# The order of ScalarE's exponential and its copies of transposed probabilities, and the place of the last block's values

**Trace summary.** The page is one execution under the profiler, slowest core; times in us unless marked ns, Lnnn a source line. Parts: engine busy times, 40 slices in busy tenths (PEclk is TensorE's granted clock), DMA queues, the critical chain, the costliest instruction groups (busy, mean ns, idle before and its releaser), DMA issues.

```text
span 390.7 us, 13738 instructions
## 1 busy us (share of the span) xinstructions
PE 373.3 (96%) x5312; PEld 327.3 (84%) x5312; DVE 301.5 (77%) x814; ACT 218.5 (56%) x692; POOL 124.6 (32%) x262
## 2 busy tenths in 40 slices
PE   5999999999999999999999999999999999989984
PEld 4888788988888898988889889888888978878973
DVE  7367777687777788987878888787798888698872
ACT  1344646564646645566655566655664565664642
POOL 1312422321433424133315233341325241423313
PEclk9999999999999999999999999999999999999999
DMA  8732522121131122210123201111011101110111
GB/s 269 232 99 62 137 55 54 36 55 48 20 110 24 26 39 73 81 59 9 18 66 70 66 8 29 17 31 22 21 17 29 29 21 19 18 33 14 25 36 37
DMA packets 49338, 20.68 MB, mean 53 GB/s; under 512 B 41262, under 2 KB 45713, under 8 KB 49274
## 3 DMA queue, kind: packets, MB, share of 16 engines
q1 hardware_dynamic: 45530, 10.43, 12.7%
q10 hardware_dynamic: 3744, 9.38, 7.6%
HBM read 12.57 MB, written 2.41 MB: 38 GB/s over the span
## 4 chain that ended last, share of the span: by engine, by line
PE 86%; DVE 5%; ACT 3%; issue 2%; DMA 2%; POOL 1%; SPq 0%; POOLq 0%; ACTq 0%
PE ps L494 12%; PE ps L572 9%; PE ps L599 9%; PE ps L610 7%; PE ps L584 6%; PE ps L621 5%; PE ps L544 4%; PE ps L548 4%; PE ps L546 4%; PE ps L622 4%; PE ps L524 3%; PE ps L530 2%; PE ps L528 2%; PE ps L566 2%; PE ps L642 2%; PE ps L632 2%
## 5 line engine op out<-in xcount | busy, mean ns | idle before, releaser
L965 DVE TENSOR_REDUCE psum<-probs 113x12 f32<-113x588 f32 x64 | 48.6, 760 | 33.9 <-ACT probs L808 33.9
L822 ACT COPY pt<-ps 113x339 f32<-113x339 f32 x128 | 50.2, 445 | 33.4 <-PE ps L599 32.8
L939 DVE TENSOR_REDUCE mx<-ps 113x12 f32<-113x588 f32 x64 | 48.7, 761 | 17.1 <-PE ps L572 16.6
L494 PE MATMUL ps<-tokw,xs 128*128 128x192 f32 (+1 forms) x300 | 56.3, 336 | 4.4 <-DMA tokw<-in_tokw 4.1
L443 POOL TENSOR_SCALAR shift<-mv,rstd 128x1 f32<-128x1 f32 (+1 forms) x50 | 14.2, 283 | 141.6 <-ACT rstd L857 141.6
L432 POOL TENSOR_SCALAR kbd<-k,const 64x294 f32<-64x294 f32 x64 | 34.7, 552 | 73.2 <-ACT q L801 67.5
L494 PEld LDWEIGHTS ps<-tokw,xs 128*128 128x128 f32 (+1 forms) x300 | 48.9, 192 | 7.1 <-DMA xs<-in_x 4.7
L599 PE MATMUL ps<-const,probs 113*113 113x113 f32 x384 | 50.0, 266 | 4.6 <-DVE probs L974 4.0
L599 PEld LDWEIGHTS ps<-const,probs 113*113 113x113 f32 x384 | 44.3, 178 | 9.5 <-issue 8.0
L974 DVE TENSOR_TENSOR probs<-probs,rsum 113x588 f32<-113x588 f32 x64 | 50.1, 782 | 2.2
L946 DVE TENSOR_TENSOR probs<-ps,mx 113x588 f32<-113x588 f32 x64 | 49.4, 772 | 2.2
(11 more groups left out here) (93 smaller groups left out, 785.0 us busy)
## 6 DMA issues: line engine op xcount, KB each, us to landing
xs<-in_x ACTq DMA_DIRECT2D x22, 384.0 KB, 3.8
vbd<-vrow SPq DMA_DIRECT2D x160, 18.4 KB
out<-o SPq DMA_DIRECT2D x24, 96.0 KB, 1.8
xs<-in_x SPq DMA_DIRECT2D x2, 384.0 KB, 6.4
tokw<-in_tokw ACTq DMA_DIRECT2D x3, 192.0 KB, 3.6
w<-in_w SPq DMA_DIRECT2D x1, 472.5 KB, 4.2
xs<-in_x SPq DMA_DIRECT2D x3, 128.0 KB, 3.4
add<-in_add SPq DMA_DIRECT2D x1, 361.5 KB, 7.2
```

Of the source, the lines that this page charges most:

```text
L494: last = nc.tensor.matmul(ps[0:k, bank, 0:E], xs[:, b % XS, m, 0:k], tokw[:, m, :], start=(m == 0), stop=(m == KX - 1))
L822: nc.scalar.copy(pt[n % 2][:, 3 * half:3 * half + 3, :].rearrange("p g i -> p (g i)"), ps[0:PP, 2 + half, 0:3 * PP]).then_inc(pt_ready[hal ...
L939: nc.vector.tensor_reduce(mx[n % 2][:].rearrange("p (b h) -> p b h", b=2), score_view(n), AX.X, ALU.max).then_inc(mx_ready, 1)
L965: nc.vector.tensor_reduce(psum[:].rearrange("p (b h) -> p b h", b=2), probs_view(n), AX.X, ALU.add).then_inc(sum_ready, 1)
```

**Starting point.**

- median of 3 runs: 392.89 us (392.25 to 393.26)
- profiled execution: 392.47 us, its span 390.7 us
- granted TensorE clock: 0.998
- TensorE matmul busy: 373.3 us, 96% of the span
- VectorE busy: 301.5 us, 77%
- ScalarE busy: 218.5 us, 56%
- GpSimd busy: 124.6 us, 32%
- chain that ended last: TensorE 86%, VectorE 5%, ScalarE 3%, issue 2%, DMA 2%

**Computes.**

```python
h = patches(x) @ W.T                                       # (64, 49, 192)
q, k, v = split_heads(h @ w_attn + b_attn)
s = (q * 16 ** -0.5) @ k.T + (q * 16 ** -0.5) @ rel.T      # causal
h = layernorm(h + softmax(s) @ v @ w_proj + b_proj)
p = softmax(h @ Wg.T + bg); combine = top2(p)
hw = (h @ A + ba) * combine
q, k, v = split_heads(h @ Wqkv.T + bqkv + 2 * (hw @ Bm + combine @ bb))
h = layernorm(h + softmax(q @ k.T * 0.25) @ v @ Wproj.T + bproj)
```

**Modification.** In a slot that holds block products (embedding, first or second projection), has no transpose of a normalised block and comes after slot 0, ScalarE makes the exponential before it copies the transposed probabilities; this is so in 36 slots. The values of the last block of layer 2 are projected one slot later, behind the last scores and into PSUM bank 7, and the last scores wait for one block of values fewer; the filler matmuls wait for those values instead of the last routed block. In the slot of an urgent second projection the transposed normalised block goes to bank 5 instead of bank 4. Where the next slot transposes a normalised block and has no output projection, ScalarE computes the inverse deviation of layer 1 before it copies the attention output.

```diff
 def h1_bank(n):
+    if any(urgent(b) for b in qkv2s(n)):
+        return 5
     return 6 if turns(n) and not qkv2s(n) else 4
...
                         pe.wait_ge(L2.qk_ready, BLOCKS)
-                        pe.wait_ge(L2.v_rows, BLOCKS)
+                        pe.wait_ge(L2.v_rows, BLOCKS - 1)
...
             def keep_busy(count):
-                pe.wait_ge(hw_ready, BLOCKS)
+                pe.wait_ge(L2.v_rows, BLOCKS)
...
                     if n == LAST - 1:
                         scores(L2, attention(LAST)[1], LAST)
+                        project_v(L2, BLOCKS - 1, values2(BLOCKS - 1), (hw_ready, BLOCKS), 7)
                 for b in turns1(n):
                     if h1_bank(n) == 6:
                         bank6 = transpose_h1(b, 6, bank6)
+                    elif h1_bank(n) == 5:
+                        bank5 = transpose_h1(b, 5, bank5)
...
-                    bank5 = project_v(L2, b, values2(b), bank5)
+                    if b < BLOCKS - 1:
+                        bank5 = project_v(L2, b, values2(b), bank5)
...
-                if before:
+                copies_late = bool(len(turns(n)) + len(embeds(n)) + 2 * len(qkv2s(n)) >= 1 and not turns1(n) and n > 0)
+                if before and not copies_late:
                     take_pt(n - 1)
                 for b in turns1(n):
                     take_h1(b, h1_bank(n))
...
                 if layer and n < LAST:
                     exponent(n)
+                if before and copies_late:
+                    take_pt(n - 1)
...
-                    if urgent(b):
+                    if urgent(b) and b < BLOCKS - 1:
                         take_v(L2, b, 0, SLOT2)
...
+                if n == LAST - 1:
+                    take_v(L2, BLOCKS - 1, 0, SLOT2, 7)
+                norm_first = bool(turns1(n + 1) and not out1(n + 1) and not out2(n + 1))
+                if norm_first:
+                    for b in out1(n):
+                        inverse_deviation(L1, b)
                 if before:
                     take_y(n - 1, u)
...
-                for b in out1(n):
-                    inverse_deviation(L1, b)
+                if not norm_first:
+                    for b in out1(n):
+                        inverse_deviation(L1, b)
```

More of the change, by code:

```diff
@@ L577, in scores, with project_v @@
                 last.then_inc(scores_done, 1)
-            def project_v(L, b, parts, free):
+            def project_v(L, b, parts, free, bank=5):
                 k = tokens(b)
@@ L583, in project_v @@
                 for m, (src, w) in enumerate(parts):
-                    last = nc.tensor.matmul(ps[0:k, 5, 0:E], src[:, 0:k], w[:, V0:V0 + E],
+                    last = nc.tensor.matmul(ps[0:k, bank, 0:E], src[:, 0:k], w[:, V0:V0 + E],
                                             start=(m == 0), stop=(m == len(parts) - 1))
@@ L808, in exponent, with take_v @@
                 nc.scalar.activation(p, p, ACT.Exp).then_inc(exp_ready, 1)
-            def take_v(L, b, at, slot_of):
+            def take_v(L, b, at, slot_of, bank=5):
                 k = tokens(b)
@@ L814, in take_v @@
                     act.wait_ge(pv_done, slot_of[last_tile(b - VR)] + 1)
-                nc.scalar.copy(L.vrow[b % VR][0:k], ps[0:k, 5, at:at + E]).then_inc(L.v_rows, 1)
+                nc.scalar.copy(L.vrow[b % VR][0:k], ps[0:k, bank, at:at + E]).then_inc(L.v_rows, 1)
             def take_pt(n):
```

**Forecast.** The prediction took TensorE as the limit through the middle of the run. From 392.9 us it subtracted 1.2 (earlier exponential), 0.6 (fifth bank) and 0.8 (moved values), giving 390.3 us, range 388.2 to 392.5.

**Outcome.** The kernel now needs 0.78% less time.

The changed kernel takes 389.28 us (median of 20 runs, 388.44 to 391.96) against 392.79 us (20 runs, 391.87 to 396.35), 3.5 us less. The ratio is 0.9922, with a 95% interval of 0.9904 to 0.9940. The profiled execution of after has a span of 388.0 us, 2.7 us less than before, although the first weighting of values began at 27.93 us in it and at 27.03 us in that of before: the input loads at the start differ from one execution to the next. From the first weighting of values (the matmuls of L610 before, L612 after) to the last it is 355.27 us before and 351.70 us after, so 3.57 us are won behind the start.

The account below looks back on a forecast made before the run.

Parts of the forecast that it names:

- The sum of 2.6 us: Whole kernel: 1.2 us from the earlier exponential, 0.6 from the fifth bank, 0.8 from the moved last values.
- its largest term: Reordered slots before the tail: 1.2 us won by making the exponential ahead of the copies of transposed probabilities.
- the three things that the sum counted: Earlier exponential 1.2 us, transposed normalised block in the fifth bank 0.6 us, last block's values projected later 0.8 us.
- of the other 2.9 us I count 1.2 us as won: Transposes of probabilities waited 4.0 us for scaling, 1.1 in the tail; of the other 2.9, earlier exponentials win 1.2.
- about 0.9 us sooner: In one traced slot the exponential, begun at 148.14 us after subtraction ended at 147.17, could begin this much earlier.
- The copies do not starve the product: In that slot the copies end 0.5 to 0.7 us later, near 148.9, still before their product at 149.06.
- the forecast way to a slower kernel: Slots without output projection: copies wait for subtraction and exponential, weighting starves, 0.4 us in ten slots, 395.5 us; slower chance 0.10.
- The fifth bank: Near the end: it removes one matmul's 0.6 us wait for the copy of the normalised block.
- The last block's values: Near the end: moving them takes at least 0.87 us of matmuls from before the next scores; counted 0.8 us.
- where TensorE otherwise runs filler: Near the end: the moved value products were to land in time that TensorE otherwise spends on filler.
- TensorE as the limit: Middle of the run: matmuls cover 96% of the span, so earlier softmax pays only where TensorE stands still for it.

**Why the prediction was right about the time and wrong about what makes it.**

The measured 389.28 us lies in the forecast range, 388.2 to 392.5 us, and a gain was forecast as likeliest. The sum of 2.6 us was too small against 3.5, and its largest term stood on the wrong cause. That the time was met is in part luck: changed alone, the three things that the sum counted won 0.17, 0.39 and 0.62 us between the first and the last weighting of values, 1.2 us in all, and the other 2.2 us came only with the reordered inverse deviation, for which the sum had no term. (The remaining 0.27 us lie in two slots that differ as much between executions without an edit.)

**The main cause.** Of the 3.57 us that the profiled execution won between the first and the last weighting of values, 2.24 us lie behind five slots of the static schedule (17, 25, 33, 43, 51; a slot is the stretch in which one attention chain is worked), and they come from two reorderings of ScalarE: the exponential ahead of the copies of transposed probabilities, and the inverse deviation ahead of the copy of the attention output. Three of the five, with 1.56 us, need both; the other two, with 0.68 us, need the inverse deviation alone. With both orders changed in those five slots alone and nothing else, the kernel took 390.40 us against 392.49, and the five slots won 2.22 us. With the exponential alone in front, in all 36 slots, the five won 0.06 us; with the inverse deviation alone in front, 0.69 us. Where both are needed, the softmax held TensorE by 0.6 us at the transposes of the probabilities, and right behind them the transposes of the normalised block needed a norm that came almost as late. Taking the first wait away alone only moved it: TensorE's waiting for the scaling fell from 4.0 to 2.2 us, and its waiting for the norm rose from 1.1 to 3.0. In the other two the softmax was in time, and the norm alone held TensorE by 0.4 us.

**The step that failed: "of the other 2.9 us I count 1.2 us as won", credited to the earlier exponential.** These 2.9 us were TensorE's waits for scaled probabilities ahead of the tail. The waits that went were three of 0.6 us; two, 1.0 us in all, stayed. But the step asked only what the transposes of probabilities waited for, not what the next instruction of TensorE needed and when that would be there. With the exponential alone in front the five slots won 0.06 us and one other slot 0.11, in place of 1.2. The reordered inverse deviation, which makes the 1.8 us of waits worth anything and wins 0.34 us in each of two slots by itself, had no term in the sum at all, though TensorE's waits in the trace of before showed 1.1 us for the norm. The step also began from an exponential that could start "about 0.9 us sooner", counted from the end of the subtraction; in the slot that this was read from it came 0.66 us sooner, because ScalarE was busy with earlier copies until 147.45 us, after the subtraction's end at 147.17.

**The copies do not starve the product: right.** The forecast was that in one slot of the trace the delayed copies end near 148.9 us, ahead of the weighting product that needs them, at 149.06. On the clock of before they end at 148.84, and the product starts when it did. Up to slot 58 no slot became longer by more than 0.08 us, so the forecast way to a slower kernel, 0.4 us lost in ten slots, did not come about.

**The fifth bank, counted at 0.6 us: the mechanism was right, the size was not.** With the transposed normalised block in bank 5, TensorE's wait for its copy goes, and with the bank changed alone the slot of the urgent projection was 0.66 us shorter. The next slot gave 0.27 us back, waiting for GpSimd's masked keys, so 0.39 us were kept (0.41 in the changed kernel).

**The last block's values, counted at 0.8 us: right in kind, 0.6 us in size.** With their projection alone moved one slot later, behind the last scores, they won 0.62 us (0.56 in the changed kernel). The limit was named beforehand, that the last scores still wait for GpSimd's masked keys; it weighed more than counted: the scores waited 0.37 us for them with the values moved alone and 0.56 in the changed kernel. That the moved products land "where TensorE otherwise runs filler" was not so: the filler matmuls are 42 before and after, and the products took the place of the 1.1 us for which TensorE had waited for the last but one softmax.

**TensorE as the limit: right, and it is why so little came of so much.** VectorE's idle time ahead of the softmax's sum fell by 12.7 us, while 36 exponentials moved forward; ahead of its maximum, where it waits for TensorE, it rose by 8.3. The five gaps of TensorE that these reorderings closed were 0.4 to 0.6 us long; elsewhere the earlier exponentials paid 0.11 us. The Trainium skill, Perfetto Trace Analysis, section Optimization Strategy, advises to find the gaps on the engine that is being optimised and the semaphores that hold it there. The trace agrees, by the five gaps.

**What to carry to other kernels.**

Before counting a wait of the limiting engine as won, read the next instruction in its list and when that one's inputs are there: one edit wins no more than the time until that next wait takes over. Two edits whose run times alone show nothing (393.5 us each, against 392.5) can be worth 2 us together when they serve two waits that stand behind each other, so try them joined before dropping either. With a static schedule, align two traces by a repeated instruction and subtract slot by slot: here slots without an edit agreed within 0.05 us between executions, except for two that differed by 0.13, where run times whose start varied by some us did not resolve 0.7. Such slots show only in further executions, so compare more than two.

**What the hardware showed that was not expected.**

Changing the bank made one slot 0.66 us shorter, and the next gave 0.27 us back, waiting for the masked keys. These rows put that down to GpSimd slowed by VectorE. In before the four operations that mask the keys at 358.45 us ran undisturbed (duration in ns: min, median, max; first and last start in us):

```profile
L432 POOL TENSOR_SCALAR kbd<-k,const x4: 511/512/512, 358.5 to 359.9; 64x294 f32<-64x294 f32 x4
```

In after the first of them starts while VectorE still scales the probabilities; timeline:

```profile
355.70 0.77 DVE L993 TENSOR_TENSOR probs<-probs,rsum 113x588 f32<-113x588 f32 x1
...
356.07 0.78 POOL L434 TENSOR_SCALAR kbd<-k,const 64x294 f32<-64x294 f32 x1 [4.26 <-ACT q L808]
```

It takes 0.78 us in place of 0.51, and with the bank changed alone it took 0.78 as well. In all three it starts 0.30 us behind the start of the weighting of values, and the scores that need the keys start 1.45 us behind that weighting in before and 1.72 in after: later by the same 0.27. A 128x1 operation of GpSimd that takes 0.27 us elsewhere took 0.72 at 367.46 us in after, again under VectorE's scaling (367.27 to 368.04). The scaling reads two operands from SBUF. The Trainium skill, GPSIMD Engine Reference, section Specifications, states that GpSimd shares its SBUF interfaces with VectorE, with contention where an instruction of VectorE has two SBUF inputs. These rows agree, with 0.27 and 0.45 us. An operation that is made earlier can so meet another engine's and lengthen it.

The same stands ahead of the last masked keys in before: GpSimd's normalisation of 128x192 at 369.72 us took 1.11 us, against 0.50 at 363.92, while VectorE scaled from 369.85 to 370.62, and the keys started at 370.81. With the values moved alone it took 1.11 us again. So part of the limit that the moved values met may be this disturbance; no run separates it.
